# A graph and mixture-of-experts layer on one core: spare 512-column products on TensorE between the gather and the experts

### What is the reference?

```python
xt = layernorm(x)                                   # 6250 x 256
probs = softmax(xt @ Wr + br)                       # 8 experts
top_p, top_idx = top_k(probs, 2)
weights = top_p / top_p.sum(-1, keepdims=True)
xe = layernorm(xt)[None] * ln_g[:, None] + ln_b[:, None]
h = gelu(einsum('end,edh->enh', xe, W1) + b1)       # hidden 1024
y = einsum('enh,ehd->end', h, W2) + b2
out = x + (weights[:, :, None] * y_of_the_two_experts).sum(1)
```

### What was edited?

PE gets a helper, keep_warm(n), that issues n bf16 products of 512 columns from the constants (reinterpreted as bf16) into the PSUM bank B7, each with start and stop; nobody reads that result. It is called ahead of the router's pairs (24), behind each pair (2), behind the last pair and ahead of the wait for the picks (40), behind the rank products (50), behind each of the seven slot groups (3), and behind the gates' transposes (30): 215 products.

```diff
             pe.wait_ge(router_in, 32)
 
+            warm = CONST[:, :].bitcast(BF16)
+
+            def keep_warm(n):
+
+                for _ in range(n):
+                    mm(B[7][:, :], warm[:, 0:P], warm[:, 0:2 * D], start=True, stop=True)
+
+            keep_warm(24)
+
             def transpose_x2(j):
...
                 if j + 1 < NPAIR:
                     transpose_x2(j + 1)
                 router_product(j)
-
+                keep_warm(2)
+
+            keep_warm(40)
             pe.wait_ge(pick_ready, 1)
             flat = both.rearrange("p t e -> p (t e)")
             mm(B[2][:, 0:NE], tri, flat, start=True, stop=True)
             mm(B[3][:, 0:NE], ones, flat, start=True, stop=True).then_inc(ranks_ps, 1)
+            keep_warm(50)
 
 
             pe.wait_ge(zero_ready, 1)
...
                 last.then_inc(pc_used, 1)
+                keep_warm(3)
             mm(B[5][:, 0:2 * ST], zero_row[:, 0:P], zero_row[:, 0:2 * ST], start=False, stop=True).then_inc(tokens_ps, 1)
             pe.wait_ge(gates_ready, 1)
             for c, gate in enumerate((gate0, gate1)):
                 last = nc.tensor.transpose(B[6][0:NT, c * P:(c + 1) * P], gate, ident)
             last.then_inc(gates_T_ps, 1)
+            keep_warm(30)
```

### Where does the old version spend its time?

The page is one execution under the profiler, slowest core; times in us unless marked ns, Lnnn a source line. Parts: engine busy times, 40 slices in busy tenths (PEclk is TensorE's granted clock), DMA queues, the critical chain, the costliest instruction groups (busy, mean ns, idle before and its releaser), DMA issues.

```text
span 2577.9 us, 54413 instructions
## 1 busy us (share of the span) xinstructions
PE 2203.5 (85%) x12043; PEld 1767.6 (69%) x12044; DVE 1313.0 (51%) x2361; ACT 1193.6 (46%) x3065; POOL 1495.1 (58%) x1493
## 2 busy tenths in 40 slices
PE   0999995788888888888888886658999999999995
PEld 0677774666666666666666664554999999999995
DVE  8799997555555555555555564543122222222221
ACT  2444442566666666666666664462233333322221
POOL 6766565677777777777777776101544444444442
PEclk9999997899999999999999999756999999999998
DMA  4000003233333333333333338455666666666664
GB/s 137 1 1 1 1 1 113 86 104 105 99 99 98 99 98 99 98 98 100 98 99 98 99 118 82 81 182 182 213 183 183 181 180 178 178 180 182 183 183 134
DMA packets 140076, 298.89 MB, mean 116 GB/s; under 512 B 31634, under 2 KB 80868, under 8 KB 139783
## 3 DMA queue, kind: packets, MB, share of 16 engines
q0 software_dynamic: 72672, 143.45, 22.5%
q1 hardware_dynamic: 67367, 155.03, 18.5%
HBM read 264.21 MB, written 40.58 MB: 118 GB/s over the span
## 4 chain that ended last, share of the span: by engine, by line
PE 58%; DVE 14%; DVEq 11%; issue 8%; DMA 4%; POOL 4%; ACT 0%; POOLq 0%; SPq 0%; ACTq 0%
PE B L1350 21%; PE B L1443 15%; PE B L1452 14%; DVE ACC L542 5%; DVEq L660 5%; DVE BIG L655 4%; DMA BIG<-table,W2A 3%; DVEq L783 2%; PE B L1339 2%; PE B L1324 2%; PE B L1412 1%; PE B L1390 1%; DVEq L791 1%; DVE W1A L542 1%; POOL W2A L467 1%
## 5 line engine op out<-in xcount | busy, mean ns | idle before, releaser
L491 POOL DMA_INDIRECT BIG<-table,W2A x880 | 834.3, 948 | 349.8 <-issue 223.5
L542 DVE TENSOR_TENSOR ACC<-ACC,B 128x512 f32 x880 | 605.4, 688 | 448.1 <-PE B L1350 320.7
L1350 PE MATMUL B<-BIG 128*128 128x256 f32 x1760 | 438.7, 393 | 106.8 <-DVE ACC L542 64.8
L1350 PE MATMUL B<-BIG,W2A 128*128 128x256 f32 x1760 | 437.6, 390 | 86.7 <-DVE ACC L542 55.7
L1040 ACT ACTIVATE BIG<-B,SMALL 128x128 f32<-128x128 f32 (+1 forms) x889 | 251.2, 388 | 524.0 <-PE B L1443 524.0
L1350 PEld LDWEIGHTS B<-BIG 128*128 128x128 f32 x1760 | 305.9, 190 | 238.9 <-issue 206.8
L1350 PEld LDWEIGHTS B<-BIG,W2A 128*128 128x128 f32 x1760 | 301.6, 189 | 199.7 <-issue 167.1
L1443 PEld LDWEIGHTS B<-BIG,W1A 128*128 128x128 f32 x3360 | 393.5, 193 | 7.9 <-DVE BIG L545 2.6
L1443 PE MATMUL B<-BIG,W1A 128*128 128x128 f32 x3360 | 394.3, 276 | 2.0 <-DVE BIG L545 2.0
L1452 PE MATMUL B<-W2A,BIG 128*128 x1680 | 380.2, 379 | 0.9 <-DVE BIG L542 0.7
L517 POOL DMA_INDIRECT sums<-BIG,SMALL x105 | 170.6, 1625 | 334.5 <-DMA sums<-BIG,SMALL 289.1
(11 more groups left out here) (214 smaller groups left out, 2198.0 us busy)
## 6 DMA issues: line engine op xcount, KB each, us to landing
W1A<-in_w SPq DMA_DIRECT2D x105, 1024.0 KB, 5.1
BIG<-table,W2A POOLq DMA_INDIRECT x880
W2A<-in_w SPq DMA_DIRECT2D x1, 8192.0 KB, 30.1
sums<-ACC SPq DMA_DIRECT2D x1, 6400.0 KB, 22.7
table<-ACC SPq DMA_DIRECT2D x7, 896.0 KB, 7.1
out_dram<-sums SPq DMA_DIRECT2D x1, 6250.0 KB, 21.9
W2A<-in_x SPq DMA_DIRECT2D x1, 6144.0 KB
token_x<-BIG SPq DMA_DIRECT2D x24, 256.0 KB, 2.1
```

The costliest lines, as they stand in the source:

```text
L491: pool.indirect_dma_start(G[h][:, u, :], None, table, bass.IndirectOffsetOnAxis(ap=idx_s[h][:, u:u + 1], axis=0)).then_inc(gath[h][u // 2] ...
L542: return dve.tensor_tensor(o, a, b, op)
L1350: last = mm(B[u][:, k * D:(k + 1) * D], OH[h % 2][:, u, k * P:(k + 1) * P], G[h][:, u, :], start=True, stop=True)
```

### What were the times without the change?

| what | us |
|---|---|
| median of 3 executions (lowest, highest) | 2579.94 (2579.68, 2581.04) |
| the profiled execution, its own time | 2579.8 |
| its span | 2577.9 |
| PE busy over the span | 2203.5 |
| DVE busy | 1313.0 |
| ACT busy | 1193.6 |
| last gather products of the sums end | 1637.5 |
| router's pairs, on the chain of waits | 1656.1 to 1710.7 |
| the load of W2A (8192 KB): issued, issue to landing | 1705.4, 30.1 |
| the expert numbers (0.5 KB, behind it): issued, issue to landing | 1728.5, 7.9 |
| slot-table products, on the chain of waits | 1740.2 to 1777.6 |
| first product of the first expert slot (32 records), then of a later one | 5.79, 3.57 |

### Did it help?

Change in run time: +1.0%.

| | us |
|---|---|
| before, median of 4 executions beside it (lowest, highest) | 2580.35 (2579.68, 2581.04) |
| changed, median of 4 (lowest, highest) | 2606.28 (2605.84, 2606.82) |
| ratio, 95% interval | 1.0101 (1.0083 to 1.0118) |
| the changed kernel's profiled execution, and its span | 2605.84, 2604.0 |

The account below looks back on a forecast made before the run. Between the gather and the experts, PE at 1.2 GHz was taken to bound the router stage and slot tables. Terms -14 - 12.6 - 2.5 + 2.7 + 3.6 gave -23 us, 2557 us; expected 2556 us, range 2544 to 2592.

Parts of the forecast that it names:

- that the clock would be up in the loops: Router pairs and slot groups: wide spare products hold 2.4 GHz there; 22 pairs save 14 us, seven slot groups 12.6 us.
- that a slot group falls from 5.34 us to 2.67 with the clock: Slot tables: 14 products fall from 5.34 to 2.67 us plus 0.87 for spares; seven groups save 12.6 us.
- The pair's price with the clock up: Router loop: a pair of tiles falls from 2.46 us to 1.23 plus 0.58 for spares, 1.8 us; 22 pairs save 14 us.
- the spares' price: A 512-column spare product costs at most about 0.29 us at 2.4 GHz and 0.57 at 1.2, estimated from a slot-table product.
- The strongest way to the other side: Both loops: spares too thin to lift the clock, pairs pay 0.85 us more, groups 1.3, near 2610 us; slower overall 0.26.
- The 40 spares behind the last pair: Ahead of the wait for the picks: the 40 products take 11.6 us in a wait of 9.2, hidden by that.
- The 50 behind the rank products: Behind the rank products: the 50 lie in the wait of 11.7 us and the one behind it.
- The 30 behind the gates: Behind the gates' transposes: the 30 spares take 8.7 us against 5.0, giving back 3.6 us.
- the first experts win: First expert products: they save 2.5 us (5.79 against 3.57 us, and a little).
- The give-back of 2.7 us through the expert numbers behind the load of W2A: Ahead of the slot tables: a faster router waits for expert numbers landing behind W2A's 30.1 us load, costing 2.7 us.

### Why was the prediction wrong?

It forecast 2556 us in a range of 2544 to 2592; the kernel took 2606.28.

**The main cause: the spare products in the two loops run at 1.2 GHz and stand on the path, and they don't raise the clock.** TensorE (PE) is the bound of both loops, so what is added to them is paid. With 2 spare products of 512 columns behind each pair of tiles a pair went from 2.46 to 3.23 us, and the router ended 17.8 us later; with 3 behind each group of 14 slot products the groups went from 37.4 to 46.1 us. With these spares alone taken out again the kernel took 2581.35 us against 2580.42 of before (ratio 1.0003, interval 0.9994 to 1.0013): the whole loss is theirs.

**The step that failed first: that the clock would be up in the loops.** The sum held the gains for the case "if the clock is up", and faster got a chance of 0.68, with no row that showed the clock up in such a loop. What the rows did show was the opposite for these loops without spares, 54 and 38 us of busy PE at a granted clock of 0.5 (1.2 GHz). In the changed kernel the clock stayed at 0.5 through both loops. With 4 or with 6 spares a pair it went to 1.0 in the second pair and stayed there to the last. It was not for want of a good start: with the spares run on up to the first slot group, that group was entered at 1.0 and lost it after 3.6 us. In the pairs the same run entered at 1.0, but behind the second pair came a wait of 3.1 us, in which the clock fell, so whether 2 a pair would hold a clock that is already up stays open; they did not raise one.

**The second failed step, hidden by the first: that a slot group falls from 5.34 us to 2.67 with the clock.** That was 12.6 of the 23 us forecast, and the higher clock gives none of it. A group took 5.47 us at a granted clock of 1.00 and 5.34 at 0.50. The price was worked out as nanoseconds for each column and halved with the clock, without asking what sets it. Measured by itself at 1.00, a product with its 210 moving columns 28 bytes apart takes 0.38 us, and 0.092 with them packed. The equally strided weights cost nothing on the chain. The Trainium skill, "SBUF — State Buffer", "Door 1: The DMA port swizzle", says that SBUF has lines of 16 bytes and that each access that crosses to a new line pays for it. Columns 28 bytes apart always cross, and the moving operand agrees (4.1 times slower); that the line is the cause is not shown, since no run tried another stride.

**The pair's price with the clock up was right, the spares' price too high.** With the clock up a pair's own work fell to 0.44 + 0.79 = 1.23 us, as forecast, and a spare took 0.22 us at 2.4 GHz and 0.43 at 1.2, where 0.29 and 0.57 had been estimated from the slot product, whose cost is that of its stride. The Trainium skill, "TensorE: Matmul & The Clock Gate", "Wait — 56ns, not 53.3ns?", gives 215.7 and 426.7 ns for 512 columns. The traces agree, with 6.48 us for 30 and 1.28 us for 3. Even so the gain is small, because the spares needed are paid out of it: 2.11 us a pair with four and 2.54 with six, against 2.46 with none.

**The strongest way to the other side, near 2610 us, is what happened,** by its mechanism: spares too few to lift the clock, a price of some 0.85 us a pair (0.77 measured) and 1.3 us a group (1.23). Slower had the smaller chance, 0.26, although the rows spoke for it.

**The smaller terms.** The 40 spares behind the last pair start at 1.2 GHz and take, with that pair's two, 10.6 us in the wait of 9.2 for the picks; they give that back in the two rank products, which now run at 2.4 GHz (1.33 us for 3.0). The 50 behind the rank products are hidden in the wait for the slot operands. The 30 behind the gates cost 1.9 us where 3.6 was forecast, and the first experts win 2.1 where 2.5 was. The give-back of 2.7 us through the expert numbers behind the load of W2A did not come up in the changed kernel, whose router is slower; with four spares a pair and a faster router it did, at 2.0 us: the 0.5 KB took 9.94 us to land instead of 7.9.

### What carries over to other kernels?

Spare work for the clock is free only where the engine waits; inside a loop that TensorE bounds it must first raise the clock and then pay for itself, and here two a pair did not raise it, six gave back all they won, and four left 0.35 us a pair, which did not show clear of the noise in the whole kernel (ratio 0.9991, interval 0.9981 to 1.0). Before halving a product's time for twice the clock, find a stretch, or make one, that shows this very product at the higher clock: a strided moving operand took 0.38 us at either. Here the layout is the larger lever: 98 slot products at 0.38 us are 37.4 us, and at the packed 0.092 us they would be 9 us at 2.4 GHz, an estimate from these numbers that no run tried, and that leaves out what VectorE and ScalarE would then take to write the operands packed. A busy PE does not say that the clock will rise: it stood at 0.5 over 54 us of which PE was busy 53.89.

### What did the runs show of the hardware?

- The stride of the moving operand set the price of a bf16 product of 210 columns, 0.38 us against 0.092 packed, a factor of 4.1; the same stride in the weights left the chain as it was (5.30 against 5.26 us for 14).
- The clock fell from 1.0 to 0.5 inside a group of such strided products, with PE busy without a break, 3.6 us after the group began; the 30 spares behind another such group took 9.01 us instead of 6.48. Behind a third such group, which ran its 5.30 us at 1.0, the 30 spares took 6.48.
- The loop of pairs stayed at a granted clock of 0.5 with 2 spare products of 512 columns behind each pair, and rose to 1.0 in the second pair and stayed there with 4 and with 6.
- A 0.5 KB transfer that SyncE issued behind one of 8192 KB landed after 7.9 to 9.9 us, within 1 us of the large one's end (issued at 1705.4 us and landed 30.1 us later in the kernel before, where the small one, issued at 1728.5, took 7.9). With four and with six spares a pair it stood on the chain of waits ahead of the slot tables.
